# Experts' second product token-major in fp32 and weighed on VectorE, with the layer-1 graph step done once on packed core tokens

### Which function is being tuned?

```python
# layer 0, graph: all 128 tokens of every graph
h = (1 + eps) * n + adj @ n                       # n = layernorm(x)
x = x + relu(h @ W1 + b1) @ W2 + b2               # hidden 256
# layer 0, experts: E = 8, hidden 256, the two best by gate score, weight 1
y[e] = gelu(n @ W1[e] + b1[e]) @ W2[e] + b2[e]
x = x + sum_e mask[:, e] * y[e]
# layer 1, graph: five node groups, all inside tokens 0 to 24 of each graph
for g, nodes in enumerate(GROUPS):                # 25, 9, 7, 6, 6 nodes: 53 slots
    A = sym_normalized(adj[nodes, nodes] + I)
    out = relu(A @ (relu(A @ (n[nodes] @ W1[g]) + b1[g]) @ W2[g]) + b2[g])
    fused[nodes] += softmax(fusion_w)[g] * out
x = x + fused                                     # tokens 25 to 127 are unchanged
# layer 1, experts: E = 8, hidden 128, the two best, softmax weights of the two
out = n + sum_e combine[:, e] * (gelu(n @ w1[e] + b1[e]) @ w2[e] + b2[e])
x = x + out
```

### Which lines change?

- Four groups of two graphs take the place of three groups, so every expert matmul of the first product is 256 tokens wide; eight phases, four of each layer.
- The second product is one fp32 matmul for each block of 128 tokens and chunk, with the hidden values as the stationary operand and the weights (128 columns, not split) moving. Its result is token-major: one PSUM unit for each expert of a phase, in a ring of three banks.
- VectorE takes each unit out of PSUM with `scalar_tensor_tensor`: it multiplies by the token's router weight for that expert (a column with one value for each partition) and adds the running sum. The biases are one more unit of a phase. The shut matmuls, the splits of the hidden values, the copies and transposes back and the trip of the router weights through DRAM are gone.
- Tokens are permuted after layer 0's aggregation (`COLUMNS`): phases 0 and 1 hold tokens 0 to 31 of all eight graphs. They are packed into two blocks (`x2c`), on which layer 1's graph step runs once, during layer 0's later phases. Layer 1's first phase has other tokens; the core tokens are its second. The host hands in the residual in this order (`x_res`) and puts the output back in order.

```diff
-SIZES = (2, 4, 2)
-GROUPS = len(SIZES)
-FROM = [sum(SIZES[:n]) for n in range(GROUPS)]
-T = max(SIZES) * P
+GROUPS = 4
+W = 2 * P
 E = 8
 HALVES = 2
 C0 = E * HALVES
 C1 = E
-QUARTERS = 4
-QUARTER = C0 * P // QUARTERS
-STAGED = 2 * QUARTERS
-Z_RING = 3
-RING = 6
-ROWS1 = 32
-SOON = 2
-LAG = 4
+QUARTER = 4 * P
+QUARTERS0 = C0 * P // QUARTER
+SPLITS = QUARTERS0 + C1 * P // QUARTER
+Z_RING = 2
+Y_RING = 3
+H_RING = 8
+ROWS = 32
+LAG = 2
 WARM = 20
 PARTS = 3
-ONES = PARTS * E
+BIAS_AT = (4, 6)
+UNITS = E + 1
+PHASES = 2 * GROUPS
+CORE = 32
...
+CHUNKS = [(p, e, h) for p in range(PHASES) for e in range(E) for h in range(1 if p >= GROUPS else HALVES)]
+UNIT_LIST = []
+for p in range(PHASES):
+    at = BIAS_AT[p // GROUPS]
+    UNIT_LIST += [(p, e) for e in range(at)] + [(p, None)] + [(p, e) for e in range(at, E)]
+UNIT = {unit: v for v, unit in enumerate(UNIT_LIST)}
+SECOND = []
+for c, (p, e, h) in enumerate(CHUNKS):
+    if e == BIAS_AT[p // GROUPS] and h == 0:
+        SECOND.append(UNIT[p, None])
+    if h == 0:
+        SECOND.append(UNIT[p, e])
+UNIT_DONE = {u: k + 1 for k, u in enumerate(SECOND)}
...
+COLUMNS = [(0, 0, 2, 0, P, 0),
+           (1, 0, 2, CORE, P, 4 * P), (1, 0, 2, 0, CORE, 2 * P + 2 * CORE),
+           (2, 0, 2, CORE, P, 4 * P + 6 * CORE), (2, 0, 2, 0, CORE, 3 * P),
+           (3, 0, 1, CORE, P, 7 * P), (3, 1, 2, CORE, 2 * CORE, 7 * P + 3 * CORE), (3, 1, 2, 2 * CORE, P, 2 * P),
+           (3, 0, 2, 0, CORE, 3 * P + 2 * CORE)]
+NEEDS = (1, 4, 3, 4)
...
-            sp.wait_ge(s["w_lo_done"], 3 * QUARTERS)
-            for m, (n, e, experts) in enumerate(PIECES):
-                if e == 0:
-                    sp.wait_ge(s["rows_t1"], n + 1)
-                    sp.dma_start(kept[:, tok(n)], rows_t[1][0:E, tok(n)]).then_inc(rows_stored[n], 16)
-                    sp.wait_ge(rows_stored[n], 16)
-                if m >= 2:
-                    sp.wait_ge(s["weighted_done"], last_of(m - 2))
-                for k, (at, end) in enumerate(((0, SOON), (SOON, experts))):
-                    sp.dma_start(weight(m)[:, at:end, :],
-                                 kept[e + at:e + end, tok(n)].unsqueeze(0).to_broadcast([P, end - at, width(n)]))\
-                        .then_inc(weight_loaded[m][k], 16)
-            for n in range(GROUPS):
-                sp.wait_ge(s["out_done"], n + 1)
-                sp.dma_start(out[:, gs(n), :], x_out[:, gs(n), :]).then_inc(stored[n], 16)
-            for n in range(GROUPS):
-                sp.wait_ge(stored[n], 16)
+            for i in range(QUARTERS0, SPLITS):
+                load_w1(i)
+                load_w2(i)
+            for m in range(GROUPS):
+                sp.wait_ge(s["out_done"], m + 1)
+                sp.dma_start(out[:, 2 * m, :], x_out[:, 2 * m, :]).then_inc(stored, 16)
+                sp.wait_ge(s["weighed"], UNITS * (GROUPS + m + 1))
+                sp.dma_start(out[:, 2 * m + 1, :], x_out[:, 2 * m + 1, :]).then_inc(stored, 16)
+            sp.wait_ge(stored, 16 * B)
...
-            def weigh(c):
-                p, layer, n, t = CHUNKS[c]
-                w = width(n)
-                dve.wait_ge(s["gelu_done"], c + 1)
-                m = [k for k, piece in enumerate(PIECES) if piece[0] == n and piece[1] <= t][-1]
-                t = t - PIECES[m][1]
-                if t in (0, SOON):
-                    dve.wait_ge(weight_loaded[m][1 if t else 0], 16)
-                V.tensor_tensor(hid[:, c % RING, 0:w], hid[:, c % RING, 0:w], weight(m)[:, t, :], ALU.mult)\
-                    .then_inc(s["weighted_done"], 1)
...
+            def weigh(u):
+                p, e = UNIT_LIST[u]
+                yp = two(y_at(u))
+                new = u % UNITS == 0
+                if new and p < GROUPS:
+                    dve.wait_ge(s["x1_done"], p + 1)
+                if new:
+                    dve.wait_ge(s["rows_done"], p + 1)
+                if not new:
+                    dve.wait_ge(s["weighed"], u)
+                if new and p >= GROUPS:
+                    dve.wait_ge(s["x_tokens_done"], p - GROUPS + 1)
+                dve.wait_ge(s["y_done"], UNIT_DONE[u])
+                acc = (x_out if p >= GROUPS else acc0)[:, gs(p % GROUPS), :]
+                rows = rows1 if p >= GROUPS else rows0
+                base = acc if not new else x1[:, gs(p), :] if p < GROUPS else x_tokens[:, gs(p - GROUPS), :]
+                if e is None:
+                    V.tensor_tensor(acc, yp, base, ALU.add).then_inc(s["weighed"], 1)
+                    return
+                last = None
+                for b in range(2):
+                    g = 2 * (p % GROUPS) + b
+                    def add(dst, row, n_rows):
+                        at = slice(row, row + n_rows)
+                        return V.scalar_tensor_tensor(out=dst, in0=yp[at, b, :], scalar=rows[at, g, e:e + 1],
+                                                      in1=base[at, b, :], op0=ALU.mult, op1=ALU.add)
+                    if e == E - 1 and p == 0:
+                        last = add(x2c[CORE * b:CORE * (b + 1), 0, :], 0, CORE)
+                        last = add(x3n[CORE:2 * CORE, b, :], CORE, CORE)
+                        last = add(x3n[2 * CORE:P, b, :], 2 * CORE, 2 * CORE)
+                    elif e == E - 1 and p == 1 and b == 0:
+                        last = add(x3n[0:CORE, 0, :], 0, CORE)
+                        last = add(x3n[0:CORE, 1, :], CORE, CORE)
+                        last = add(x2c[2 * CORE:P, 0, :], 2 * CORE, 2 * CORE)
+                    elif e == E - 1 and p == 1:
+                        last = add(x2c[:, 1, :], 0, P)
+                    elif e == E - 1 and p < GROUPS:
+                        last = add(x3n[:, g - 2, :], 0, P)
+                    else:
+                        last = add(acc[:, b, :], 0, P)
+                        if e == E - 1 and b == 0:
+                            last.then_inc(s["out_done"], 1)
+                last.then_inc(s["weighed"], 1)
...
+                    pe.wait_ge(s["w1_lo_done"], split_order().index(i) + 1)
             def z_mm(c):
-                p, layer, n, t = CHUNKS[c]
-                dst = z[c % Z_RING][:, 0:width(n)]
-                if t == 0:
-                    pe.wait_ge(s[f"xt_lo{layer}"], n + 1)
-                weights(2 if layer else 0, t)
+                p, e, h = CHUNKS[c]
+                layer = p // GROUPS
+                t = e if layer else e * HALVES + h
+                if e == 0 and h == 0:
+                    pe.wait_ge(s["xt_lo_done"], p + 1)
+                weights(layer, 1, t)
                 after(pe, "gelu_done", c - Z_RING + 1)
-                k = 2 if layer else 0
-                last = three(dst, expert_w(w_hi, k, t), expert_w(w_lo, k, t), xt_hi[layer][:, tok(n)],
-                             xt_lo[layer][:, tok(n)], last_=bool(layer))
-                if layer:
-                    last.then_inc(s["z_ready"], 1)
-            def shut_mm(c):
-                p, layer, n, t = CHUNKS[c]
-                if t == 0:
-                    pe.wait_ge(s["rows_t0"], n + 1)
-                mm(z[c % Z_RING][:, 0:width(n)], shut[:, t // HALVES, :], rows_t[0][:, tok(n)], start=False, stop=True)\
-                    .then_inc(s["z_ready"], 1)
+                if c == 1:
+                    pe.wait_ge(s["agg0_done"], 2)
+                at = slice((layer * C0 + t) * P, (layer * C0 + t + 1) * P)
+                mm(z_at(c), w1_hi[:, at], xt_hi[:, p, :], start=True, stop=False)
+                mm(z_at(c), w1_hi[:, at], xt_lo[:, p, :], start=False, stop=False)
+                mm(z_at(c), w1_lo[:, at], xt_hi[:, p, :], start=False, stop=True).then_inc(s["z_ready"], 1)
             def y_mm(c):
-                p, layer, n, t = CHUNKS[c]
-                w, ring = width(n), c % RING
-                dst, at = acc[p % 2][:, 0:w], tok(n)
-                if t == 0 and p >= 2:
-                    pe.wait_ge(s["y_copied"], p - 1)
-                weights(2 if layer else 1, t + (C1 if layer else 0))
-                pe.wait_ge(s[f"lo_done{c % 2}"], c // 2 + 1)
-                if t == C0 - 1 and not layer:
-                    if n == 0:
-                        pe.wait_ge(s["e0_b2_done"], 1)
-                    mm(dst, e0_b2[:, :], rows_t[0][:, at], start=False, stop=False)
-                if t == C1 - 1 and layer:
-                    mm(dst, e_b2[0:ROWS1, 1, :], rows_t[1][:, at], start=False, stop=False)
-                k, col = (2, C1 + t) if layer else (1, t)
-                last = three(dst, expert_w(w_hi, k, col), expert_w(w_lo, k, col), h_hi[:, ring, 0:w], h_lo[:, ring, 0:w],
-                             first_=(t == 0), last_=(t == (C1 if layer else C0) - 1))
+                p, e, h = CHUNKS[c]
+                layer = p // GROUPS
+                if not layer and h == 0:
+                    return
+                if e == BIAS_AT[layer]:
+                    bias_mm(p)
+                u = UNIT[p, e]
+                after(pe, "weighed", u - Y_RING + 1)
```

(210 more changed lines are left out.)

829 lines of the change are left out of this document (360 added, 469 removed), and 26 rows, old and new, of tables (ACT_PLACES, DVE_PLACES, PE_PLACES, PLACES).

### What does the profiler show before the change?

How to read it: one execution, slowest core, us unless ns; L and a number is a source line. 1 busy time by engine, 2 the same in 40 slices (tenths; PEclk the granted TensorE clock), 3 DMA queues, 4 the chain that set the end, 5 groups by cost and what they waited for, 6 DMA issues and landing times.

```text
span 193.0 us, 2515 instructions; the slowest of 8 cores (174.0 to 193.0 us)
## 1 busy us (share of the span) xinstructions
PE 158.2 (82%) x821; PEld 129.5 (67%) x821; DVE 105.6 (55%) x328; ACT 77.3 (40%) x168; POOL 76.8 (40%) x105
## 2 busy tenths in 40 slices
PE   7565896496899778999989979895689997997583
PEld 5344295495777546897658869894669974774471
DVE  2248265789696886200566862157952137962281
ACT  3161224464365663013545643454341144354130
POOL 3215102359273543102277561334620517582160
PEclk9999999579999998555999999999955569699768
DMA  5999921001000000000000033000007400018402
GB/s 98 157 377 278 254 98 52 3 0 54 2 3 0 0 2 0 0 3 0 2 0 0 2 107 114 0 5 0 0 3 259 176 3 2 0 38 126 56 27 82
DMA packets 7004, 11.50 MB, mean 60 GB/s; under 512 B 568, under 2 KB 3528, under 8 KB 6864
## 3 DMA queue, kind: packets, MB, share of 16 engines
q1 hardware_dynamic: 6704, 10.92, 20.4%
q10 hardware_dynamic: 288, 0.42, 1.2%
HBM read 10.79 MB, written 0.56 MB: 59 GB/s over the span
## 4 chain that ended last, share of the span: by engine, by line
PE 52%; DVE 16%; DMA 11%; POOL 7%; issue 6%; ACT 5%; SPq 1%; POOLq 0%; ACTq 0%; DVEq 0%
DVE normed L605 5%; DMA x_in<-in_x 5%; DMA stage<-router_weights 5%; PE z L855 5%; PE z L856 4%; PE pb L1026 4%; PE acc L855 4%; PE pb L1016 4%; PE z L857 4%; POOL rstd L510 4%; PE acc L856 4%; PE acc L857 4%; PE z L889 3%; POOL h_lo L505 2%; PE pb L940 2%
## 5 line engine op out<-in xcount | busy, mean ns | idle before, releaser
L505 POOL TENSOR_TENSOR h_lo<-hid,h_hi 128x256 fp32r<-128x256 f32 (+1 forms) x36 | 34.8, 966 | 24.7 <-ACT h_hi L367 24.7
L498 POOL TENSOR_SCALAR h_hi<-hid 128x256 fp32r<-128x256 f32 (+1 forms) x36 | 19.1, 531 | 58.0 <-ACT hid L374 48.7
L855 PE MATMUL acc<-h_hi,w_hi 128*128 128x256 f32 (+1 forms) x72 | 32.2, 447 | 4.4 <-DVE h_lo L573 4.2
L374 ACT ACTIVATE hid<-z,small 128x256 f32<-128x256 f32 (+1 forms) x48 | 25.7, 545 | 21.6 <-PE z L889 21.2
L855 PE MATMUL z<-xt_hi,w_hi 128*128 128x256 f32 (+1 forms) x72 | 28.1, 390 | 0.3 <-ACT hid L374 0.3
L856 PE MATMUL z<-xt_lo,w_hi 128*128 128x256 f32 (+1 forms) x72 | 25.9, 360 | 0.0
L857 PE MATMUL z<-xt_hi,w_lo 128*128 128x256 f32 (+1 forms) x72 | 25.6, 356 | 0.0
L856 PE MATMUL acc<-h_lo,w_hi 128*128 128x256 f32 (+1 forms) x72 | 25.2, 350 | 0.0
L857 PE MATMUL acc<-h_hi,w_lo 128*128 128x256 f32 (+1 forms) x72 | 25.1, 349 | 0.0
L573 DVE TENSOR_TENSOR h_lo<-hid,h_hi 128x256 fp32r<-128x256 f32 (+1 forms) x36 | 21.5, 601 | 5.7 <-POOL h_hi L498 5.7
L367 ACT ACTIVATE h_hi<-hid 128x256 fp32r<-128x256 f32 (+1 forms) x36 | 17.3, 482 | 11.1 <-DVE hid L586 11.1
(11 more groups left out here) (179 smaller groups left out, 246.2 us busy)
## 6 DMA issues: line engine op xcount, KB each, us to landing
stage<-in_e_w SPq DMA_DIRECT2D x12, 256.0 KB, 8.6
stage<-router_weights SPq DMA_DIRECT2D x4, 512.0 KB, 6.5
stage<-router_weights SPq DMA_DIRECT2D x2, 768.0 KB, 9.2
late_in<-in_late SPq DMA_DIRECT2D x1, 1412.0 KB, 14.5
stage<-router_weights SPq DMA_DIRECT2D x2, 256.0 KB, 4.2
small<-in_small ACTq DMA_DIRECT2D x1, 349.0 KB, 5.8
middle<-in_middle SPq DMA_DIRECT2D x1, 262.5 KB, 8.2
x_in<-in_x SPq DMA_DIRECT2D x2, 128.0 KB, 8.7
```

Source lines behind the costliest of these rows:

```text
L374: nc.scalar.activation(hid[:, c % RING, 0:width(n)], z[c % Z_RING][:, 0:width(n)], ACT.Gelu, bias=bias)\
L498: nc.gpsimd.tensor_scalar(h_hi[:, c % RING, 0:width(n)], hid[:, c % RING, 0:width(n)], 1.0, 0.0, ALU.mult, ALU.add).then_inc(s["hi_done0"], 1)
L505: nc.gpsimd.tensor_tensor(h_lo[:, c % RING, 0:w], hid[:, c % RING, 0:w], h_hi[:, c % RING, 0:w].bitcast(F32), ALU.subtract).then_inc(s["lo ...
L855: mm(dst, w_hi_, x_hi_, start=first_, stop=False)
```

### What were the times without the change?

| what | before |
|---|---|
| time, median of 3 runs (lowest to highest) | 196.88 us (194.4 to 198.69) |
| profiled execution, span of the slowest core (core 3) | 193.0 us |
| profiled execution, spans of all cores | 174.0 to 193.0 us |
| mean granted TensorE clock, core 3 | 0.863 |
| busy: TensorE, its weight loads | 158.2 us (82%), 129.5 us |
| busy: VectorE | 105.6 us (55%) |
| busy: ScalarE, GpSimd | 77.3 us, 76.8 us |
| chain that ended last, by engine | PE 52%, DVE 16%, DMA 11%, POOL 7%, issue 6%, ACT 5% |

### What was expected?

TensorE was taken to set the pace around the experts, fed by VectorE and GpSimd, with the last layer waiting for router weights; 197 - 9 - 7 - 12 - 15 - 12 + 2 = 144 us, stated as 142, range 130 to 158.

### What happened to the run time?

New time over old: 0.7182, so faster.

| what | before | after |
|---|---|---|
| time, median (lowest to highest) | 198.69 us (194.4 to 203.93), 5 runs | 141.03 us (139.43 to 141.5), 5 runs |
| ratio, 95% interval | | 0.7182 (0.7088 to 0.7276): faster |
| span of the slowest core, profiled execution | 193.0 us | 137.6 us (core 1), in an execution that took 139.43 us |
| mean granted TensorE clock, that core | 0.863 | 0.935 |
| busy: TensorE, its weight loads | 158.2, 129.5 us | 120.8, 112.7 us |

The account below looks back on a forecast made before the run.

Parts of the forecast that it names:

- The second product's price: Second product on TensorE: two fp32 matmuls per chunk at 0.13 us each replace three split ones, 9 us less.
- What the fp32 form gave back: VectorE: hidden-value splits, old weighing, half the weight splits and GpSimd port contention take away about the 36 us of new weighing.
- The graph step: Layer 1's graph step: run once, wider, 12 us less TensorE work; stalls between layers shrink by 12 us more.
- The lower clock: Graph step's hidden and support products before: 2.15 us each at full clock, 4.07 us at half, 17 to 20 us in all.
- The router weights' wait: End of the kernel: the 9.51 us wait for broadcast weights disappears, with some 5 us of short serial weighing behind it.
- VectorE as the pace of layer 1: Layer 1: a unit needs 0.55 us on TensorE and 0.6 us on VectorE, so VectorE sets the pace.
- The weighing instruction: VectorE: 128 weighing instructions added, about 0.27 us each for 128 columns, 36 us in all.
- The start: Before the first expert product, at 25.3 us before: stays, perhaps 2 us later.
- The cross-check: Whole kernel by stretches: 26 us start, 65 us layer 0, 40 us layer 1, 6 us end and overhead give 137.
- The rival of a starved TensorE: TensorE loop: at 0.6 us per PSUM operation, VectorE starves TensorE, its clock halves, about 204 us; chance of slower 0.02.
- the shut matmuls: TensorE: the 64 chunk widths of shut matmuls go, 7 us less.

### Why was the prediction right in its sum and wrong in several steps?

The forecast was 142 us with a range of 130 to 158; 141.03 us was measured. The main cause of the 58 us gained is that work and waits left the path between TensorE's expert matmuls, above all in layer 1's graph step. With that step left out the kernel before took 168.7 instead of 199.6 us (29 us less by the ratio, 31 by the medians), the kernel after 134.9 instead of 141.0 (6.1 us less): 23 to 25 us of the gain come from doing it once on packed tokens and in the shadow of layer 0. Replacing the split second product by fp32 alone, in the old order, gave 13 to 15 us (184.6 us). Taking the router weights' trip through DRAM away alone gave 5 us (194.4 us), which is not clear of the noise. All three together gave 52.8 us (147.1 us). The last 12 us between that kernel and the new one without its graph step were not taken apart; the shut matmuls are in them, 7.5 us by their distances in the trace before (32 at 0.12 and 16 at 0.23 us).

- **The second product's price: wrong, in its sign.** The prediction put an fp32 matmul of 128 columns at 0.13 us or less, since eight had taken 1.05 us, and expected 9 us less TensorE work. The eight entries were four matmuls: the trace keeps two records for one in fp32. It costs 0.22 us, by 8 records in 0.89 us after the change, and by the run with 128 of them added, which took 27.8 us longer (0.217 us each). The 192 of them take about 42 us where the split matmuls took 33 (three of 0.117 us over 96 chunk widths), so TensorE had 9 us more to do. "FP8 and Floating Point Precision" of the Trainium skill, section TensorE Precision Notes, states that true FP32 takes "4 passes through PE array". An estimate from it, four times 128 columns at 2.4 GHz, is 0.213 us, and the trace agrees with its 0.22.
- **What the fp32 form gave back: missed.** The prediction netted the splits of the hidden values against the new weighing on VectorE and gave them no time of their own. In the old order, the fp32 form without them shortened the kernel by 13 to 15 us although TensorE got about 8 us more, so what it took away was worth some 21 to 24 us, an estimate that holds if all of TensorE's added work lay on the path. Three engines in turns stood between a gelu and the second product; GpSimd's busy time fell from 76.8 to 23.0 us in that run.
- **The graph step: right in mechanism and nearly in size.** Two terms stood for it: 12 us of TensorE work, and 12 us of stalls between the layers that packed tokens and two more layer-0 phases would cover. The pair of runs without the step shows 23 to 25 us for both. The work was a little undersized: the two large products took 20.6 us on the slowest core before (three times 2.15 or 4.07 us each) and take 4.9 us now. Before, TensorE waited 3.2 us between 66 and 74 us and 4 us between 131 and 142 us on that core, and the granted clock behind both was 0.54 and 0.52 for 16 to 17 us, in which the step's matmuls ran. After, the step stands in a stretch with a granted clock of 1.00.
- **The lower clock: priced only in the graph step.** By the spans and granted clocks of all cores, an estimate of the time that it cost is 27 us in the kernel before (one minus the mean granted clock, times the span), 21 us without the graph step, 20 us with the fp32 form, 11 us with all three parts gone and 7.5 us in the kernel after. So up to some 20 us of the gain are clock. They are no part of their own but lie within the savings above, and the sum had no term for those outside the graph step.
- **The router weights' wait: the mechanism stood, the size did not.** Some 15 us were booked for the 9.51 us transfer and the short serial weighing behind it. Taking only the trip away gave 5 us: the chain of weigh, high part and rest part took its place near the end. That chain went with the fp32 form, not with the trip.
- **VectorE as the pace of layer 1: wrong.** The claim was 0.55 us of TensorE and 0.6 us of VectorE for a unit. The first number carries the wrong price of the fp32 matmul; the trace has 0.80 us for TensorE (0.36 first product, 0.44 second) and 0.61 us for VectorE, which waits: from 118 to 134 us TensorE is busy for 16.00 of 16 us, VectorE for 12.53.
- **The weighing instruction: undersized.** It was scaled from 0.48 us at 256 columns to 0.27 us at 128; 0.344 us was measured, so halving the columns saved only 0.14 us, and the 134 such instructions took 46 us, where 36 us had been booked. "VectorE: DVE Perf Modes" of the Trainium skill, section The TRN2 errata, states that operations with a source in SBUF run slower than the architectural spec "by a fixed cost per instruction, not by a constant factor"; the two durations look like such a fixed cost, but the 0.344 us has one operand in PSUM, and no run here separates that. It cost no time, since VectorE had the room.
- **The start: wrong in its sign.** It was to come 2 us later. The cores begin their first expert product at 20 to 22 us, where they began at 22 to 26 us before.
- **The cross-check: errors that cancel.** It had 65 us for layer 0 and 40 us for layer 1. From the first gelu of each to the end of its last, core 1 took 77 and 34 us.
- **The rival of a starved TensorE: did not happen.** It needed 0.6 us for each weighing instruction; they took 0.344.

So the near hit is in good part luck. Too much was booked for the second product's matmuls (18 us, from 9 less to 9 more) and for the trip and its tail (some 10 us). Too little was booked for what left with the splits (some 21 to 24 us, against nothing) and for the 12 us that remain beside the three parts, where the sum had 7 us less for the shut matmuls and 2 us more for the start.

### What carries over to other kernels?

Before pricing an operation from a row's count, divide the count by what the code issues: here `x8` stood for four fp32 matmuls, and the price was off by two. Look for the wait that stands in line behind the one that you take away: without the weights' trip the split chain was there, and only 5 of 15 us came. An fp32 matmul that costs more on TensorE (0.44 against 0.35 us for 256 columns) can still be the faster form if it frees three engines and a chain between two products.

### What did the runs show of the hardware?

The same gap of idle TensorE did not always bring the lower clock. In one execution of the kernel before, cores 3 and 4 were both idle for 3.2 us between 66 and 74 us; behind it core 3 had a granted clock of 0.54 for 17 us, core 4 one of 1.00. What decided it no run here shows. Where the clock fell, the price was not the gap but twice the time for the matmuls behind it (4.07 instead of 2.15 us for 20 records). In the kernel after, TensorE runs 73 us at a granted clock of 0.98.

One fp32 matmul leaves two records in the trace (384 records for 192 matmuls). It took 0.22 us for 128 columns and 0.43 to 0.45 us for 256, where three split matmuls of 256 columns took 0.35 us.

The slowest of VectorE's weighings of 512 columns took 1.48 us in the kernel before, where their mean is 0.81 us, and 1.79 us in the run without the weights' trip, where it is 0.85 us. Both ran in part beside a GpSimd subtraction of 1.67 or 1.75 us; whether one slows the other was not tested.
